# Feature transposes by fp32r products, a bias product over 128 rows, and the sort started earlier

**Trace summary.** How to read it: one execution, slowest core, us unless ns; L and a number is a source line. 1 busy time by engine, 2 the same in 40 slices (tenths; PEclk the granted TensorE clock), 3 DMA queues, 4 the chain that set the end, 5 groups by cost and what they waited for, 6 DMA issues and landing times.

```text
span 1444.7 us, 16361 instructions
## 1 busy us (share of the span) xinstructions
PE 1305.7 (90%) x4342; PEld 731.7 (51%) x4342; DVE 1118.6 (77%) x2072; ACT 812.4 (56%) x1776; POOL 928.6 (64%) x840
## 2 busy tenths in 40 slices
PE   4939999999999999979999999999999998965993
PEld 3527666666666566434444444444444433864871
DVE  4786777777777657489999999999999988683225
ACT  2336666666666565066666666666666654831330
POOL 6136777666677576548877888888888832364215
PEclk8969999999999999989999999999999999967995
DMA  8107667655679764778888888888888753624547
GB/s 253 54 5 272 261 234 285 256 192 231 245 265 346 287 236 185 304 245 295 302 294 299 297 297 299 300 296 298 294 294 295 265 180 91 214 96 165 165 132 216
DMA packets 103935, 344.52 MB, mean 238 GB/s; under 512 B 16424, under 2 KB 17340, under 8 KB 93860
## 3 DMA queue, kind: packets, MB, share of 16 engines
q0 software_dynamic: 59040, 194.28, 38.7%
q1 hardware_dynamic: 44804, 149.19, 28.1%
HBM read 216.61 MB, written 126.80 MB: 238 GB/s over the span
## 4 chain that ended last, share of the span: by engine, by line
PE 77%; DVE 9%; ACT 4%; issue 4%; POOL 3%; DMA 2%; SPq 0%; DVEq 0%; POOLq 0%; ACTq 0%
PE PS L1892 20%; PE PS L1897 19%; PE PS L1828 13%; PE PS L2009 5%; PE PS L1712 2%; PE PS L1765 2%; PE PS L1702 2%; PE PS L1786 2%; DVE RR L1254 2%; PE PS L1774 2%; PE PS L1684 2%; PE PS L1826 2%; ACT RR L943 1%; DMA X<-in_x 1%; PE PS L1794 1%
## 5 line engine op out<-in xcount | busy, mean ns | idle before, releaser
L710 POOL DMA_INDIRECT RR<-node_table,RR x332 | 465.3, 1402 | 152.6 <-issue 91.9
L943 ACT ACTIVATE RR<-RR 128x256 f32<-128x256 f32 x996 | 407.1, 495 | 235.8 <-PE PS L1897 196.5
L694 POOL DMA_INDIRECT edge_records<-RR x316 | 322.6, 1021 | 162.5 <-issue 73.3
L1892 PE MATMUL PS<-RR 128*125 128x512 f32 x664 | 306.7, 604 | 28.9 <-DVE RR L1420 12.4
L1897 PE MATMUL PS<-RR 128*125 128x512 f32 x664 | 299.3, 592 | 0.0
L1254 DVE TENSOR_TENSOR RR<-PS,RR 128x512 f32<-128x512 f32 x237 | 162.1, 688 | 112.8 <-PE PS L1828 112.3
L1892 PEld LDWEIGHTS PS<-RR 128*125 128x125 f32 x664 | 118.7, 189 | 210.8 <-issue 197.2
L1897 PEld LDWEIGHTS PS<-RR 128*125 128x125 f32 x664 | 124.6, 188 | 160.3 <-issue 160.3
L1828 PE MATMUL PS<-wf_high,h_high 128*128 128x512 f32 x316 | 159.4, 504 | 2.5 <-ACT RR L897 2.5
L1420 DVE TENSOR_TENSOR RR<-RR 128x1536 f32<-128x1536 f32 (+1 forms) x88 | 146.0, 1659 | 0.0
L1828 PE MATMUL PS<-wf_high,h_low 128*128 128x512 f32 x316 | 125.8, 398 | 0.0
(11 more groups left out here) (328 smaller groups left out, 1937.8 us busy)
## 6 DMA issues: line engine op xcount, KB each, us to landing
RR<-edge_records SPq DMA_DIRECT2D x78, 1040.0 KB, 5.1
expert_inputs<-RR SPq DMA_DIRECT2D x8, 2560.0 KB, 14.0
RR<-in_L_ffn_beta_w SPq DMA_DIRECT2D x8, 1024.0 KB, 7.4
expert_w_raw<-in_L_ffn_expert_w SPq DMA_DIRECT2D x8, 1024.0 KB, 6.5
expert_outputs<-RR SPq DMA_DIRECT2D x27, 256.0 KB, 2.0
edge_records<-RR POOLq DMA_INDIRECT x332, 3.1
RR<-node_table,RR POOLq DMA_INDIRECT x332, 4.3
RR<-edge_records SPq DMA_DIRECT2D x10, 520.0 KB, 3.7
```

Source lines behind the costliest of these rows:

```text
L694: g.indirect_dma_start(out=rec_dram, out_offset=place, in_=ST[:, j, :], in_offset=None).then_inc(scattered[c], 16)
L710: g.indirect_dma_start(out=GB[:, q % GBS, t, 1:5, :].rearrange("p k n -> p (k n)"), out_offset=None, in_=tab_dram, in_offset=bass.Indirect ...
L943: last = a.activation(MB[:, q % MBS, t, k:k + 5:4, :], GB[:, q % GBS, t, 0:k + 3:k + 2, :], ACT.Copy, scale=RB[:, q % RBS, t, 4 * C + k:4 ...
L1892: te.matmul(PS[0:NT, b, :], OH[:, q % OHS, t, 0:NT], GB[:, q % GBS, t, 1:5, :].rearrange("p k n -> p (k n)"), start=(t == 0), stop=(t == n ...
```

**Timings so far.**

| what | value |
|---|---|
| median of 3 runs | 1444.72 us (1444.62 to 1445.79) |
| the profiled execution's own time | 1446.48 us |
| its span | 1444.7 us |
| TensorE (PE) busy | 1305.7 us, 90% |
| VectorE (DVE) busy | 1118.6 us, 77% |
| GpSimd (POOL) busy | 928.6 us, 64% |
| ScalarE (ACT) busy | 812.4 us, 56% |
| L1828, second filter layer, on the chain that ended last | 13% of the span |
| L1826, bias product of a step, on that chain | 2% |
| L1786, feature transposes, on that chain | 2% |
| TensorE busy, 30 to 71 us / 71 to 103 us / 130 to 430 us | 39.95 / 9.57 / 290.62 us |

**Computes.**

```python
xn = _layernorm(x)
xs = xn[:, :C] @ (W_in2f_s / np.sqrt(C))                 # node table
h = softplus(f_ij @ Wf1 + bf1) - LOG2                    # 40000 x 20 -> 40000 x 128
W = (h @ Wf2 + bf2) * rcut_ij[:, None]                   # four of its six blocks of 128 are used by this output
agg = jax.ops.segment_sum(x_ij, idx_i, num_segments=n)   # x_ij: products of W, gathered nodes, directions
```

**Modification.** The staged features' tile is declared fp32r; its transposes become plain fp32r products with an identity rounded to fp32r. The bias parts and the ones take 128 partitions, the bias rows from the third on being zero and the ones there too. The receiving blocks and the first three counts of the sort stand ahead of the statistics of tiles 2 to 9 on VectorE; the prefix products stand behind tile 4 instead of tile 8 on TensorE. Rounding of the weights and staging of the first two feature tiles stand at tile 4 of ScalarE's list, and their low parts ahead of the prefix on VectorE.

```diff
-        Fst = r2(2 * STEP * P).rearrange("p (h c r) -> p h c r", h=2, r=P)
+        Fst = rounded("feature_columns", fst_at, [P, 2, STEP, P], r2_base)
...
-        b2hl = rounded("b2_parts", b2_at, [2, 4 * C], r2_base)
-        ones2 = sb("ones_rounded", [2, P], F32R)
+        b2hl = rounded("b2_parts", b2_at, [P, 4 * C], r2_base)
+        ones2 = sb("ones_in_two_rows", [P, P], F32R)
+        ident_r = sb("ident_rounded", [P, P], F32R)
...
+        COUNT_TILE = 4
...
+            g.memset(b2hl[:, :].bitcast(F32), 0.0)
+            g.affine_select(out=two_rows, in_=ones[:, 0:P], compare_op=ALU.is_gt, fill=0.0, base=2, pattern=[[0, P]],
+                            channel_multiplier=-1)
...
                 if t == 4:
+                    act.wait_ge(consts, 3)
+                    a.activation(ones2[:, :], two_rows, ACT.Copy)
+                    a.activation(ident_r[:, :], ident[:, :], ACT.Copy).then_inc(w_rounded, 1)
...
+                    stage_f(0)
+                    stage_f(1)
...
-            statistics(range(2, NB), 1)
-            inverse_root(range(2, NB), 1)
-            for t in range(2, XNS):
-                normal(t)
...
             receiving_blocks()
-            for t in range(NB):
-                if t + XNS < NB:
-                    normal(t + XNS)
+            for t in range(3):
                 count_block(t)
+            statistics(range(2, NB), 1)
+            inverse_root(range(2, NB), 1)
+            normal(2)
+            normal(3)
+            for t in range(3, NB):
+                count_block(t)
+                if t + 1 < NB:
+                    normal(t + 1)
+            dve.wait_ge(w_rounded, 4)
+            stage_f_low(0, 0)
+            stage_f_low(0, 1)
...
-                if t == NB - 2:
+                if t == COUNT_TILE:
                     pe.wait_ge(counts_ready, NB)
...
-                    last = te.transpose(PS[:, 0, j * P:(j + 1) * P], Fst[:, c % 2, j, :], ident[:, :])
+                    last = te.matmul(PS[:, 0, j * P:(j + 1) * P], Fst[:, c % 2, j, :], ident_r[:, :], start=True, stop=True)
```

More of the change, by code:

```diff
@@ L169, in gps_layer @@
         hT = r2(2 * 512).rearrange("p (h n) -> p h n", h=2)
-        Fst = r2(2 * STEP * P).rearrange("p (h c r) -> p h c r", h=2, r=P)
+        fst_at = at[0]
+        r2(2 * STEP * P)
         b2_rows = r2(4 * C)
@@ L205, in gps_layer @@
         dsti = c1(RC1).bitcast(I32)
+        two_rows = c1(P)
         c1_early = c1.at
@@ L621, in _ @@
             g.memset(meta[:, :, :], 0.0)
+            g.iota(kd[:, :], pattern=[[P, SPARE]], base=-REM, channel_multiplier=1,
+                   allow_small_or_imprecise_dtypes=True).then_inc(consts, 1)
             g.memset(rcut[:, :], 0.0).then_inc(edge_zero, 1)
@@ L633, in _ @@
             g.dma_start(wf1[32:32 + R, :], Wf1).then_inc(wf_in, 16)
-            g.iota(kd[:, :], pattern=[[P, SPARE]], base=-REM, channel_multiplier=1,
-                   allow_small_or_imprecise_dtypes=True).then_inc(consts, 1)
             pool.wait_ge(edge_in, 16 * 6)
@@ L640, in _ @@
             g.tensor_tensor(ssq, ssq, rtmp[:, :, 2], ALU.add).then_inc(nrm_sq, 1)
-            step(g.memset(Fst[:, :, :, :], 0.0))
-            g.memset(Fst[:, :, :, R:R + 1], 1.0)
+            step(g.memset(Fst[:, :, :, :].bitcast(F32), 0.0))
+            g.memset(Fst[:, :, :, R:R + 1].bitcast(F32), 1.0)
+            g.memset(b2hl[:, :].bitcast(F32), 0.0)
+            g.affine_select(out=two_rows, in_=ones[:, 0:P], compare_op=ALU.is_gt, fill=0.0, base=2, pattern=[[0, P]],
+                            channel_multiplier=-1)
             g.affine_select(out=tie, in_=ones[:, 0:X8 * X8].rearrange("p (a b) -> p a b", b=X8), compare_op=ALU.is_gt,
@@ L659, in _ @@
             g.tensor_scalar(b2f[:, 0:C], b2f[:, 0:C], float(np.sqrt(3.0)), None, ALU.mult).then_inc(w_ordered, 1)
-            pool.wait_ge(w_rounded, 1)
+            pool.wait_ge(w_rounded, 2)
             pool.wait_ge(w_ordered, 1)
@@ L813, in stage_f @@
                 first = m % CHUNK * STEP
-                a.activation(Fst[:, m % 2, :, 0:R].bitcast(F32R), Fe[:, m // CHUNK % 2, first:first + STEP, :], ACT.Copy)\
+                a.activation(Fst[:, m % 2, :, 0:R], Fe[:, m // CHUNK % 2, first:first + STEP, :], ACT.Copy)\
                     .then_inc(f_high, 1)
@@ L840, in _ @@
             a.preload_act_table_set("natural_log_exp_and_others")
-            a.activation(ones2[:, :], ones[0:2, 0:P], ACT.Copy)
             evac_xT(2)
@@ L852, in _ @@
                     a.activation(wf2_high[:, :, :], wf2[:, :, :], ACT.Copy).then_inc(w_rounded, 1)
+                    stage_f(0)
+                    stage_f(1)
                 if t == 6:
                     act.wait_ge(w_ordered, 2)
[L855 to L859, removed]
+                    a.activation(b2hl[0:2, :], b2f, ACT.Copy).then_inc(w_rounded, 1)
             act.wait_ge(b2_psum, 1)
@@ L1189, in normalise, with stage_f_low, blank_features @@
                     .then_inc(signal, 1)
+            def stage_f_low(i, c):
+                m = i * RING + c
+                dve.wait_ge(f_high, m + 1)
+                first = m % CHUNK * STEP
+                v.tensor_tensor(Fst[:, c % 2, :, 32:32 + R], Fe[:, m // CHUNK % 2, first:first + STEP, :],
+                                Fst[:, c % 2, :, 0:R].bitcast(F32), ALU.subtract).then_inc(f_staged, 1)
+            def blank_features():
+                last = (CHUNKS - 1) * CHUNK * STEP
+                v.memset(Fe[:, (CHUNKS - 1) % 2, FULL - last:LOOPED - last, :], 0.0)
             dve.wait_ge(consts, 2)
@@ L1193, in _ @@
             receiving_blocks()
-            for t in range(NB):
-                if t + XNS < NB:
-                    normal(t + XNS)
+            for t in range(3):
                 count_block(t)
+            statistics(range(2, NB), 1)
[9 more added lines that the diff above has]
+            stage_f_low(0, 1)
+            v.tensor_tensor(wf1_low[:, :], wf1[:, :], wf1_high[:, :].bitcast(F32), ALU.subtract).then_inc(wf2_l, 1)
+            v.tensor_tensor(wf2_low[:, :, :], wf2[:, :, :], wf2_high[:, :, :].bitcast(F32), ALU.subtract)\
+                .then_inc(wf2_l, 1)
             step(v.tensor_copy(meta[:, 0:RC1, 4].bitcast(I32), dsti))
@@ L1206, in _ @@
                 add_base(b)
[L1208 to L1219, removed]
             def stage(i, c):
@@ L1358, in filters @@
                 column(i, c, 3)
[L1360 to L1365, removed]
             stage_f_low(0, 2)
@@ L1796, in layer1 @@
                     .then_inc(z_psum, 1)
-            pe.wait_ge(w_rounded, 4)
+            pe.wait_ge(w_rounded, 5)
             te.matmul(PS[:, 3, :], ones2[:, :], b2hl[:, :], start=True, stop=True).then_inc(b2_psum, 1)
```

**Estimate beforehand.** It took the sort on VectorE to bound the end of the stretch before the steps, and TensorE the steps. From 1444.7 us it took 14 us (sort) and 31 us (41 us less about a quarter): 1399.7 us, range 1386 to 1430.

**Effect.** New time over old: 0.9756, so faster.

The kernel takes 1409.84 us (median of 4 runs, 1408.26 to 1410.20) beside 1444.67 us before (4 runs, 1443.92 to 1445.79): a ratio of 0.9756, 95% interval 0.9739 to 0.9773, so 34.8 us less. The ratios are estimated over the runs and can differ a little from the quotient of the two medians.

What follows compares the result with a forecast made beforehand.

Steps and rivals of the forecast that it cites:

- Main cause: Bias product in the steps: over 128 rows it runs like its neighbours, 0.37 us a step, 29 us over 79 steps.
- The part given back: In the steps: about a quarter of the 41 us comes back as waits on VectorE, GpSimd and attention's shifts; 31 us left.
- the transposes: Four transposes per step as fp32r products: 0.28 us instead of 0.36, no gap behind, 0.15 us a step, 12 us.
- The rival of the prediction: Transposes: 128-column fp32r at fp32's rate costs 39 us; if bias gaps also stay, 1470 us; chance of slower 0.04.
- the sort: Before the steps: receiving blocks and three counts fill VectorE's 14.92 us idle, prefix comes from tile 4; 14 us less.

**Why the prediction was right in its main cause and wrong in one term.**

The prediction was 1400 us, with 1386 to 1430 us; measured are 1409.84 us. The direction and the main cause held, the sum was 10 us too good. Of these, 4.4 us lie in the steps (31 us forecast, 26.6 us measured); by the medians, an estimate, the other 6 us lie in the start. That the steps came so near is in part luck: a term of 12 us that was worth nothing stood against a loss of 10 us that was 4 us.

**Main cause: the bias product over 2 rows stopped TensorE from loading weights ahead, 79 times.** The step was: with 128 rows the late loads before and behind it go, 0.37 us a step, 29 us in all. It held. With this part alone the kernel took 1419.32 us instead of 1446.60 us, 27.3 us less, most of what the whole change gave, and the steps shrank from 474.64 to 449.41 us; in the changed kernel the product behind the bias product starts 0.23 us after it, where it was 0.43 us. Taking only 64 of the 128 rows in the changed kernel brought the late loads back, and 1436.55 us; taking 96 left 1409.58 us. So the gain is neither a matter of the work (zero rows were added) nor of very few rows: a product over 2 or 64 rows among products over 128 is loaded late and makes the next load late, one over 96 or 128 is not, and the boundary lies between 64 and 96. The Trainium skill, "TensorEngine Tiling (Array Packing)", sections "Key Properties" and "When to Use Tiling", says that a change of tiling mode drains TensorE and that row tiling is for contractions of up to 64 rows. If the products of 2 and of 64 rows were worked in such a mode, they would drain the stream twice a step, and that of 96 rows would not; the starts measured, 0.33, 0.41 and 0.35 us apart at 64 rows and 0.23 and 0.24 us at 96, agree. That the modes are what changes was not read from any trace here; the loads issued late were.

**The part given back.** The step was: a quarter of the gain of the steps comes back as waits, some 10 us, since VectorE, GpSimd and the attention's shifts already stand on the chain. What came back was less, and for another engine: the first filter layer's waits for ScalarE's copy of the transposed features rose from 10.4 to 14.4 us, in ten waits. They rose by as much with the bias product over 128 rows alone. 79 times the 0.38 us between the starts is 30 us, less 4.0 us is 26 us, and the steps shrank by 26.58 us.

**The step that failed: the transposes.** The prediction took four of them from 0.36 to 0.28 us and the gap behind them away, 0.15 us a step, 12 us. Measured is nothing: with the transposes alone the kernel took 1446.03 us beside 1446.60 us (ratio 0.9994, 0.9984 to 1.0003). Four fp32r products of 128 columns take 0.39 us, a little more than four fp32 transposes with 0.36 us, and the product behind starts its successor after 0.28 instead of 0.32 us, which cancels. I had taken it that a type with a faster stream would be faster here too. But an fp32r product of 128 columns takes 0.10 us, where its share of the 0.23 us for 512 columns would be 0.06 us, so it is not bound by its columns; and each has a weight load of its own. That these loads set the pace fits, and was not tested. Nor do the fp32 transposes go at the pace of fp32 products, of which one of 512 columns takes 0.86 us (from 415.76 to 416.62 us) in the trace before, and a quarter of it would be 0.22 us: they take 0.09 us each. The Trainium skill, "TensorE: Matmul & The Clock Gate", section "Back-to-back issue gap", gives about 81 ns for each pair of load and product at 128 columns; the trace has 98 ns, about a fifth more. The rival of the prediction, fp32r at 0.21 us a product, did not happen either. Nor is the gap behind the transposes one of type alone: against 0.23 us in the stream it was 0.09 us and is 0.05 us with no change of type. What the rest of it is stays open.

**The term that was too large: the sort.** The step was: VectorE was idle for 14.92 us, the receiving blocks and three counts of about 9 us fit there, and the start of the steps moves by 14 us. The mechanism held, and the size did not: TensorE's wait of 15.35 us went, and the steps start 12.35 us earlier in the profile of the shortest execution. With the new order ahead of the steps alone the kernel took 1437.19 us instead of 1446.60 us, 9.4 us less, and its steps started 8.3 us earlier. The 9 us of work took 12.7 us in the profile of the changed kernel (12.65 to 25.35 us) and 14.1 us in that of the new order alone, since single instructions of VectorE took 1.97 or 2.58 us there instead of 0.32 us. So the statistics, which started at 23.46 us, now start at 25.35 to 29.34 us in the five profiles of kernels with the new order, and the start of the steps lies at 90.02 to 94.94 us with them. The start of the steps now hangs in part on when the edges' targets land, which they did between 12.6 and 14.7 us; before, the sort began at 30.69 us, long after. What slows those instructions was not tested. In all five profiles the slowest one is what VectorE has under way beside GpSimd's product over 128x939 values, and it ends 0.2 us after that product.

The parts alone sum to 27.3 + 0.6 + 9.4 = 37.3 us, and the change as a whole measured 34.8 us; the intervals of the ratios, some 2.4 us to either side each (1.4 us for the transposes), cover that difference.

**What to carry to other kernels.**

Look in a stream of full products for one that takes few rows: its price is not its own time but the weight load issued late before it and the one behind it, here 0.38 us each time; padding the contraction with zero rows to 96 or 128 was free. That holds for one short product among full ones; what several in a row cost was not measured. A type with a faster stream need not help products so short that the columns do not set their pace. When work is moved into an engine's wait for a transfer, it takes on the jitter of its own transfer, and what runs beside it may stretch it; count on less than the idle time in the trace.

**What the runs showed of the hardware.**

- A product over 64 rows among products over 128 had its weights loaded 0.32 us after the start of the product before it, and the next load came 0.41 us after its own; over 96 rows both were issued at once and the starts were 0.23 us apart.
- Four fp32 transposes of 128x128 took 0.36 us and four fp32r products of the same size 0.39 us, in a stream in which 512 columns of fp32r took 0.23 us.
- VectorE's cast of 128x313 values took 0.32 us when it started at 12.65 us and 2.58 us when it started at 14.63 us, with GpSimd's product over 128x939 values from 15.26 to 17.03 us beside it. In five profiles the VectorE instruction under way beside that product ended 0.2 us after it.
